# The seam of a two-pass graph kernel: turns 18 units ahead, loads behind the last high parts, one store on another queue

## What was changed

Turns of the second pass stand 18 units ahead instead of 20. ScalarE's loads of the first three second-pass groups in the ring `a_full` stand behind the last high part of the first pass and at least 5 units apart. The last but one row block is stored by SP, on a semaphore from GpSimd, instead of by GpSimd.

```diff
+SECOND_AHEAD = 18
@@
     loads_at, at = {}, 0
+    last_high = max(u for u in hi_at if u < first_unit[NB])
     for g in groups[len(upper):]:
         at = max(at + 5, free_at(g)) if taken_over(g) else max(at, free_at(g))
+        if g.second and place[g.n] < NBUF and not before[g.n].second:
+            at = max(at + 5, last_high + 1)
         loads_at.setdefault(at, []).append(g)
@@
-        far = g.second or g.r <= UPPER_TO
+        far = g.r <= UPPER_TO
         for a, b in g.pieces:
-            at = max(at, g.first - (FAR_AHEAD if far else TURN_AHEAD) + a * len(g.cols))
+            ahead_by = SECOND_AHEAD if g.second else FAR_AHEAD if far else TURN_AHEAD
+            at = max(at, g.first - ahead_by + a * len(g.cols))
@@ block.sync
             for g in groups:
                 load_group(sp, g, 0)
+            r = jobs[-2][1]
+            sp.wait_ge(y_ready, 1)
+            for q in range(4):
+                sp.dma_start(out_rows[r // 2, r % 2, q], y[q * Q:(q + 1) * Q]).then_inc(last_stored, 16)
             store_last(sp, 0)
-            sp.wait_ge(last_stored, 64)
+            sp.wait_ge(last_stored, 128)
@@ block.gpsimd, row_block1
                 step(norm(g, step, y[:, :, :], inv_root))
+                if j == NJ - 2:
+                    pool.sem_inc(y_ready, 1)
+                    return
                 for q in range(4):
                     pool.dma_start(out_rows[r // 2, r % 2, q], y[q * Q:(q + 1) * Q]).then_inc(y_stored, 16)
```

More of the change, by code:

```diff
@@ L348, in build @@
         y_stored = sem("y_stored")
+        y_ready = sem("y_ready")
         pool_step = sem("pool_step")
```

## What the kernel has to compute

```
# x (8192,128) f32, adj (8192,8192) f32
def L0(X, A, w, W_agg):
    agg = relu((A @ X) @ W_agg)
    s = sigmoid(w)[:, None]
    return s * agg + (1.0 - s) * X

def L1(features, adj, weight):
    support = features @ weight
    adj_norm = adj / sum(adj, axis=1, keepdims=True)
    return relu(adj_norm @ support) + 1e-4

x = layernorm(x + L0(x, adj, L0_gnn_w, L0_gnn_W_agg))
x = layernorm(x + L1(x, adj, L1_gnn_weight))
```

## Baseline

| | |
|---|---|
| profiled execution's own time | 1648.38 us |
| its span | 1646.6 us |
| granted TensorE clock, mean | 0.993 |
| TensorE busy | 1598.4 us (97%) |
| VectorE busy | 1397.4 us (85%) |
| ScalarE busy | 445.9 us (27%) |
| GpSimd busy | 668.7 us (41%) |
| HBM over the span | 264 GB/s |
| chain that ended last | PE 81%, DVE 9%, DMA 5%, ACTq 3% |
| last row's stores issued on SP and ScalarE, from | 1639.09 us |

### Its profile

The page is one execution under the profiler, slowest core; times in us unless marked ns, Lnnn a source line. Parts: engine busy times, 40 slices in busy tenths (PEclk is TensorE's granted clock), DMA queues, the critical chain, the costliest instruction groups (busy, mean ns, idle before and its releaser), DMA issues.

```text
span 1646.6 us, 16395 instructions
## 1 busy us (share of the span) xinstructions
PE 1598.4 (97%) x5610; PEld 1038.6 (63%) x5610; DVE 1397.4 (85%) x853; ACT 445.9 (27%) x551; POOL 668.7 (41%) x961
## 2 busy tenths in 40 slices
PE   6999999999999999999999999999899999999996
PEld 2344565766677777677777777887455555555553
DVE  5667898998899978988898989889598889989894
ACT  0000232332333333333333433342112112212221
POOL 4004745045062332505050505056317455755575
PEclk9999999999999999999999999999999999999998
DMA  9999999999899498888787777779999999999990
GB/s 300 326 328 348 307 294 288 265 273 262 237 255 266 126 243 201 238 214 243 204 218 207 203 205 209 180 186 252 304 345 348 328 340 351 347 351 349 347 295 20
DMA packets 450817, 436.54 MB, mean 265 GB/s; under 512 B 29296, under 2 KB 447984, under 8 KB 450736
## 3 DMA queue, kind: packets, MB, share of 16 engines
q1 hardware_dynamic: 222560, 212.00, 46.3%
q10 hardware_dynamic: 222992, 212.19, 44.4%
q0 software_dynamic: 5184, 11.31, 2.0%
HBM read 427.52 MB, written 7.86 MB: 264 GB/s over the span
## 4 chain that ended last, share of the span: by engine, by line
PE 81%; DVE 9%; DMA 5%; ACTq 3%; ACT 1%; issue 0%; SPq 0%; DVEq 0%
PE sums L488 80%; DMA a_full<-adj 4%; DVE a_full L623 3%; DVE a_lo L628 3%; ACTq L450 3%; PE fin L544 2%; DVE in_x_hi L623 1%; DMA in_z_lo<-adj 1%; DVE in_z_lo L623 1%; DVE x_hi L628 1%; ACT a_hi L561 0%; ACTq L455 0%; DVE z_hi L628 0%; DVE in_z_hi L623 0%; ACT act_out L590 0%
## 5 line engine op out<-in xcount | busy, mean ns | idle before, releaser
L623 DVE STREAM_TRANSPOSE a_full<-a_full 128x2048 f32<-128x2048 f32 (+1 forms) x262 | 589.1, 2257 | 81.2 <-DMA a_full<-adj 81.0
L488 PE MATMUL sums<-a_full,x_full 128*128 128x512 f32 x872 | 389.7, 595 | 17.6 <-DVE a_full L623 17.6
L561 ACT ACTIVATE a_hi<-a_full 128x1024 fp32r<-128x1024 f32 x194 | 200.9, 1054 | 469.0 <-PE sums L488 252.3
L628 DVE TENSOR_TENSOR a_lo<-a_full,a_hi 128x1024 fp32r<-128x1024 f32 x194 | 258.1, 1343 | 64.3 <-ACT a_hi L561 63.9
L488 PEld LDWEIGHTS sums<-a_full,x_full 128*128 128x128 f32 x872 | 165.1, 191 | 203.2 <-issue 191.3
L488 PE MATMUL sums<-a_lo,x_hi 128*128 128x512 f32 x532 | 214.0, 402 | 0.2 <-DVE a_lo L628 0.2
L784 POOL DMA_DIRECT2D partial<-part x14 | 9.2, 660 | 486.4 <-ACT part L576 485.8
L488 PE MATMUL sums<-a_lo,z_hi 128*128 128x512 f32 x476 | 191.5, 402 | 4.9 <-DVE a_lo L628 4.8
L488 PE MATMUL sums<-a_hi,z_lo 128*128 128x512 f32 x440 | 192.2, 437 | 0.0
L488 PE MATMUL sums<-a_hi,z_hi 128*128 128x512 f32 x440 | 173.1, 393 | 0.0
L488 PE MATMUL sums<-a_hi,x_lo 128*128 128x512 f32 x384 | 164.4, 428 | 4.4 <-ACT a_hi L561 4.4
(11 more groups left out here) (113 smaller groups left out, 2166.2 us busy)
## 6 DMA issues: line engine op xcount, KB each, us to landing
a_full<-adj SPq DMA_DIRECT2D x516, 256.0 KB, 7.7
a_full<-adj ACTq DMA_DIRECT2D x516, 256.0 KB, 8.5
in_z_hi<-adj SPq DMA_DIRECT2D x100, 256.0 KB, 9.9
in_z_hi<-adj ACTq DMA_DIRECT2D x100, 256.0 KB, 10.9
in_z_lo<-adj SPq DMA_DIRECT2D x96, 256.0 KB, 9.8
in_z_lo<-adj ACTq DMA_DIRECT2D x96, 256.0 KB, 10.8
in_x_hi<-adj SPq DMA_DIRECT2D x84, 256.0 KB, 11.2
in_x_hi<-adj ACTq DMA_DIRECT2D x84, 256.0 KB, 12.0
```

The lines of the kernel that those rows point to most:

```text
L488: return nc.tensor.matmul(dst, left, right, start=start, stop=False, skip_group_check=True)
L561: nc.scalar.activation(high_of(pair), pair_of(room(unit.group), unit), ACT.Copy).then_inc(hi_done, 1)
L623: nc.vector.transpose(piece, piece).then_inc(turned, 1)
L628: nc.vector.tensor_tensor(pair_of(room(unit.group, low=True), unit), pair_of(room(unit.group), unit), high_of(pair).bitcast(F32), ALU.subtract
```

## Expected

The prediction put TensorE's idle time between the passes on the path, with VectorE and transfers full just after. Its terms, 8.4 + 1 + 0.5 - 3, gave about 7 us gained: 1640 us, 8 in 10 between 1635 and 1646.

## Measured

The edit hardly moved the run time (-0.19%).

The changed kernel takes 1644.51 us (median; 1641.57 to 1648.33) against 1647.58 us for the kernel before in the same comparison. The ratio is 0.9981 with an interval of 0.9975 to 0.9988: about 3 us, or 0.2%, faster.

A forecast was written before the change was run, and what follows sets the result against it.

The forecast's parts named there:

- the seam: Where the two passes meet: TensorE idle 8.4 us in all, nearly all of which the change could take off the path.
- The first stall: TensorE's 8.4 us idle between the passes, with ScalarE late because block loads sit in its queue ahead of high parts.
- The turns: Second-pass turns 18 units ahead instead of 20: low parts a little earlier on VectorE, no work removed, no gain counted.
- What comes back: At 1220 to 1240 us, VectorE and the transfers being full: about 3 us of the gain returns as a wait.
- The sum: Whole kernel: 8.4 us between the passes, 1 for clock, 0.5 for the store, less 3 returning, about 7 us gained.
- The store: End of the kernel: the store moved to SP has until the end to land; given 0.5 us.
- The clock: Where the passes meet: a stretch of full granted TensorE clock instead of 0.91 and 0.96 adds perhaps 1 us.

## Looking back

### Why the prediction was partly right and missed the size

I forecast a gain of about 7 us, all but 0.5 us of it from the seam between the passes, and gave "faster" a chance of 0.60; the kernel became 3 us, or 0.19%, faster. The time of 1644.51 us lies inside the range of 1635 to 1646 us, but less than half of the forecast gain came, and it came from another place.

**The main cause.** The gain is the store of the last row block but one. GpSimd's closing drain, 9.5 to 9.9 us long, is what ends last in the kernel before, and it can start only when GpSimd has issued its last stores and seen them land. With that store moved to SP the drain starts at 1632.5 instead of 1636.5 us, which is 4.0 of the 4.3 us between the two profiled spans. With only that store put on SP, and nothing else changed, the kernel took 1642.1 us against 1648.5 us before. With the loads and the turns changed and the store left on GpSimd it took 1647.8 us, a ratio of 0.9995 (0.9985 to 1.0005). The store alone has a ratio of 0.9957 (0.9944 to 0.9969) and the whole change 0.9981 (0.9975 to 0.9988), so nothing of the gain is left for the other two parts; as the two were timed on different chips, it stays open how much they cost. It also stays open why the store alone gained more, 5.1 to 9.2 us by its interval, than the 4.3 us that the traces put down to it.

**The first stall goes: right in size, half misread.** I read TensorE's 8.4 us of idle time where the passes meet as one stall, made by loads ahead of high parts in ScalarE's queue. For the high parts that held: in the changed kernel they wait for TensorE only, and the first pass's last row block is read 7.46 us sooner (8.23 us counted from the same high part ahead of the seam). But 3.7 us of the 8.4 were a wait for a low part that ended at 1143.29 us, before the first of those loads was issued at 1149.11 us; two turns in VectorE's list, 4.39 us, stood ahead of that low part. The turns, which I put at nothing, shortened it: it was 1.8 us with the turns alone at 18 units, and 3.8 us with the loads and the store changed and the turns left at 20.

**What comes back: mis-sized, and put down to the wrong engine.** I took 3 us to come back, as a wait for VectorE or for data at 1220 to 1240 us. It was 6.17 us, all of it by 1225 us, and the engine was ScalarE once more: its next four loads, which took 1.82 us to issue at 1145.54 us, took 5.34 us at 1185.02, with the transfers at 342 GB/s, and the next high part stood behind them. VectorE idled 11.39 us for it and TensorE 6.00 us in four waits, against 1.12 us in the same work before. When SP issued these four loads, and those of the next three groups, in ScalarE's place, the high part started 25.1 instead of 30.6 us after the first pass's last row block was read, and TensorE's waits in the stretch fell to 1.3 us, with VectorE's list unchanged. That run then lost far more (it took 1656 to 1693 us), since one queue brought the four groups too late. So the change moved the stall to the next loads in the same list. Whether the 8 us can be had by freeing ScalarE without losing transfer rate was not tried.

The Trainium skill, page "DMA: Bandwidth & Descriptors", section "Issuing engines are not separate DMA queues", says that issuing from several engines at once saves only the issue time on the sequencer, usually small beside the DMA itself. The runs here differ: with all second-pass loads on SP the transfers ran at 218 GB/s against some 345 GB/s on two queues, and the kernel took 1896.2 us. The issues, 1.34 us each against 12.3 us until the data landed, were small as the page has it, and still four of them held a high part for 5.34 us.

**The rest of the seam's gain does not reach the end: not foreseen.** The sum counted every us that TensorE gained as a us of the kernel. TensorE finishes 1.29 us sooner, but the end hangs on GpSimd, and GpSimd's last row on VectorE's reciprocal, which starts at 1615.31 us in both kernels. With turns 18 units ahead VectorE makes six turns instead of five between its last wait for a high part and the read of that row block, 17.84 us instead of 15.58; it had come to that wait 2.27 us sooner, and the one cancels the other. That they cancel to 0.01 us is chance. With the turns back at 20, and the rest of the change kept, the stretch was 15.58 us again, and the kernel took 1642.6 us against 1647.3 us before. I had said that the turns remove no work; that is so, but they changed which work stands ahead of the reciprocal.

**The store: mis-sized, with the wrong path.** I gave it 0.5 us, arguing that it was issued before the last row's stores and had until the end to land. The landing was not the point. What counted was how long GpSimd stayed busy ahead of its drain: 4.0 us less, and a drain 0.33 us shorter. The sign was in the profile before: the last stores were issued at 1639.09 us, the span ended at 1646.6 us, and I left those 7.5 us unexplained.

**The clock: given and taken back.** I added 1 us for a higher granted clock. It rose from 0.91 to 0.96 from 1120 to 1160 us. There idle time fell by 6.60 us (8.36 to 1.76) and the seam by 8.23, so about 1.6 us came from products that ran faster. Behind the moved stall the clock fell to 0.83 from 1190 to 1200 us, where it was 1.00 before, and the same twelve products took 6.83 us instead of 5.31. Those 1.5 us and the 4.9 us of added waits come to about what came back. The clock's mean over the span went from 0.993 to 0.994.

That the time lies inside the range is luck: the seam's gain, which was to carry it, did not reach the end, and the store, which was to count for little, did.

### What to carry to other kernels

Look at the closing instructions of every engine before pricing anything near the end: an engine with a long drain can end the kernel, as here, and then its last work, not the last store, is on the path. When compute and load issues share one in-order list, moving loads behind one block of compute puts them ahead of the next, and that block can wait instead, as it did here with the transfers at 342 GB/s; follow the list one round further before counting the gain. Compare the end of each stage, not only the waits in it: here the first pass ended 7.46 us sooner and the second took 6.17 us longer.

### What the runs showed of the hardware

GpSimd's drain at the end of the program took 9.54 us in every run in which SP stored the last row block but one, and 9.87 us in those in which GpSimd had just stored it; the other engines' drains beside it took 0.007 us (SP), 0.15 us (ScalarE), 0.73 us (VectorE) and 1.19 us (TensorE). The Trainium skill, page "VectorE: DVE Perf Modes", section "The DRAIN you can't avoid", tells of a constant drain of about 12 ns that the runtime's boilerplate puts on all five engines. The drains here stand on the line of the kernel that closes the program, and no run shows whether they are of that kind; of that size is SP's alone.

One hardware queue moved 218 GB/s at a DMA share of 1.13, two moved some 345 GB/s at 1.10. The share shows as full in both, so it can't tell a kernel that has the whole transfer rate from one that has two thirds of it; the GB/s beside it can.
